# Attention a in a hybrid block: weight splits spread over places, norm statistics in the opening, gated queries and keys moved, keys turned sooner

## The chip, the core and the metric

The kernel is one program on one core of a Trainium2 chip. The metric is the device time of that core in microseconds. The kernel before took 3039.88 us (median of 3 runs, 3036.0 to 3043.31).

## The reference, cut to what matters

Four stages with a residual each: attention a, a ternary feed-forward layer, attention b, the feed-forward layer again. The change is in attention a alone (and in the norm helper that all stages share).

```python
x = x + attn_a(layernorm(x)); x = x + ffn(layernorm(x))
x = x + attn_b(layernorm(x)); x = x + ffn(layernorm(x))      # x is [4, 512, 512]

def attn_a(h, Wq, Wk, Wv, Wo):        # 16 query heads, 4 key/value heads, D = 128
    q, k, v = h @ Wq, h @ Wk, h @ Wv  # k also makes the gates
    qs, ks = softmax(q, -1), softmax(k, -1)
    gl = log_sigmoid(k) / 16
    S = S * exp(gl_t) + ks_t v_t^T;  o_gla = qs_t S          # linear attention over time
    y = softmax(causal(rot(q) rot(k)^T / sqrt(D))) v          # softmax attention
    return (0.5 * y + 0.5 * o_gla) @ Wo
```

## The kernel before

A float32 operand is kept as two float32r tiles, `hi` and `lo`, and a product is three matmuls (`products`). To split a tile, ScalarE (ACT) copies it to `hi` and VectorE (DVE) subtracts `hi` from the source to get `lo`. Everything that TensorE (PE) reads in this stage has gone through both engines in that way.

Attention a runs in 64 steps, `s` = 0 to 63: 4 key/value heads `i`, each over 4 batches of 4 row tiles (128 rows). Step `s` finishes tile `s % 4` of batch `s // 4 % 4` for head `s // 16`. A span is 4 steps, one batch of one head. The loop starts at `s` = -7, so that norms, keys and queries run ahead; `k, r = part(s)` says which span's keys are being prepared in the step and at which of their four stages `r` it is: `r` 0 and 1 project keys and values, `r` 2 makes gates, `r` 3 turns (transposes) keys. With `s % 4`, `r` is 3, 0, 1, 2 for `s % 4` = 2, 3, 0, 1.

Each engine's program is written out by hand as one loop over `s`; semaphores (`Tally`) carry every dependence. No engine passes an instruction that waits, so the order written in each block is the order of the work. On PE a step is: `turn_queries(s+1)`, `turn_probs` for 4 heads with `project_q(s+2)` and `scores(s+1)` between, `project_out(s-1)`, `turn_gated(s+1)`, keys or gates by `r`, `linear(s+1)`, `weigh_values(s)`. The transposes share two PSUM banks (`t_bank`), so a transposition waits until the one two turns back has been read by DVE: `turn_probs(s, 1)` (L847) waits for DVE's `qt_lo` (L1185), and `turn_queries` (L808) after a step with `r` 3 waits for DVE's `kt_lo` (L1167), the next transposition for `kgt_lo` (L1169).

The pieces of the weights of a head (2 of `wkv`, 4 of `wq`, 4 of `wo`, each 128x512) come by DMA from SP's queue into two stage slots in turn; a piece is fetched when DVE has made `lo` of the piece two before it (L641 waits for `s_wlo`). `pieces_of(s)` says at the end of which step pieces are split, by `t` = `s + 7 - 16 i`:

```python
return {0: [(i, "kv", 0)], 1: [(i, "kv", 1)], 4 if i > 0 else 3: [(i, "q", p) for p in range(4)],
        7: [(i, "o", p) for p in range(4)]}.get(t, [])
```

So ACT (L952) and DVE (L1120) split all four of `wq` or `wo` in one go, ahead of the next step's `turn_queries`. The layer norm's statistics are made for four tiles at a time, in four columns that are used again: tiles 0 to 3 first, then at the end of the steps in `measured = {-5: 1, 0: 2, 4: 3}`. ACT takes their square root, which needs another function table (`ACT_TABLE_LOAD`), and loads the table for exp and log back.

GpSimd (POOL) rotates queries (L685, L689, L694) and keys (L700, L702, L706), normalises probabilities (L712) and splits the diagonal blocks (L718). DVE's `gated_queries` (L1180) and `gated_keys` (L1156) are four instructions each, over operands in SBUF.

## Time and profile before

| | |
|---|---|
| median of 3 runs | 3039.88 us |
| profiled execution | 3042.91 us, its span 3040.7 us, mean granted clock 0.961 |
| attention a in that span | 0 to about 1143 us |
| PE, DVE, ACT, POOL busy | 92%, 62%, 46%, 23% of the span |

"Busy" is the time in which an engine runs an instruction; for PE it has matmuls at either of its two clocks in it. A row of the timeline has start, duration, engine, line of the program, operation, tile written and tiles read, shapes, count, and in brackets the idle time before it and who ended it. A step's start is taken as the first of the four transpositions of `aa_rot` on PE (L808).

### The profile page before, as it was taken

The page shows a single profiled execution, that of the slowest core. Times are in us where ns is not written, and L with a number is a line of the kernel's source. Part 1 is how long each engine was busy: PE and PEld are TensorE (multiplying, and loading weights), DVE is VectorE, ACT ScalarE, POOL GpSimd, SP SyncE. Part 2 cuts the span into 40 slices and gives each one's busy share as a digit, 9 for nine tenths or more (in the row PEclk, how much of TensorE's full clock was granted, in tenths as well). Part 3 has the DMA queues.
Part 4 walks back from the last instruction along what each step waited for, and adds up shares of the span by engine and source line. Part 5 has one row for each costly group of instructions (what it writes and reads, how often), then busy time and mean ns, then how long its engine had stood idle before and what let it go on. Part 6 is the DMA issues. An engine that isn't in the chain of part 4 may idle for free. (4 is left out here: it accounts for less than half of the span.)

```text
span 3040.7 us, 44677 instructions
## 1 busy us (share of the span) xinstructions
PE 2788.6 (92%) x15405; PEld 2361.4 (78%) x15405; DVE 1881.3 (62%) x3808; ACT 1392.0 (46%) x3377; POOL 703.2 (23%) x660
## 2 busy tenths in 40 slices
PE   5889899899989993999689999999999999998999
PEld 5677787778877872888567888888888888886887
DVE  5677677666766766443266667666766666665432
ACT  4566566555655655232144444444444444443321
POOL 2455455455545540000111201010101010000000
PEclk8999999999999995999789999999999999999999
DMA  4113212212222104000201202020202020003000
GB/s 156 70 60 114 74 59 67 80 64 76 78 70 84 49 1 192 37 1 1 66 1 37 68 1 56 1 56 1 56 1 56 1 55 3 1 1 114 15 18 25
DMA packets 73006, 149.45 MB, mean 49 GB/s; under 512 B 6304, under 2 KB 39632, under 8 KB 72528
## 3 DMA queue, kind: packets, MB, share of 16 engines
q1 hardware_dynamic: 72784, 146.59, 15.5%
q8 instruction: 127, 2.08, 0.3%
q14 instruction: 95, 0.78, 0.1%
HBM read 125.33 MB, written 21.23 MB: 48 GB/s over the span
## 5 line engine op out<-in xcount | busy, mean ns | idle before, releaser
L1616 ACT ACTIVATE ab_prob<-psum,ab_ng 128x512 f32<-128x512 f32 x256 | 176.3, 689 | 225.1 <-DVE ab_ng L1710 221.8
L1622 ACT ACTIVATE ab_pt_hi<-psum 128x512 fp32r<-128x512 f32 x256 | 139.7, 596 | 187.0 <-PE psum L1502 186.7
L84 PE MATMUL psum<-ab_xt_hi,ab_w_hi 128*128 128x512 f32 x512 | 204.4, 399 | 10.4 <-DVE ab_xt_lo L154 4.5
L1437 POOL TENSOR_TENSOR ab_w_lo<-ab_w_raw,ab_w_hi 128x1024 fp32r<-128x1024 f32 x16 | 40.2, 2516 | 740.0 <-ACT ab_w_hi L1592 740.0
L84 PE MATMUL psum<-aa_wq_hi,aa_xs 128*128 128x512 f32 x512 | 199.5, 436 | 7.3 <-DVE aa_wq_lo L1120 6.5
L712 POOL TENSOR_SCALAR aa_prob<-aa_prob,aa_ri 128x128 f32<-128x128 f32 (+3 forms) x256 | 134.5, 537 | 308.8 <-DVE aa_ri L1201 308.8
L84 PE MATMUL psum<-ab_xt_hi,ab_w_lo 128*128 128x512 f32 x512 | 204.2, 399 | 0.0
L84 PE MATMUL psum<-ab_xt_lo,ab_w_hi 128*128 128x512 f32 x512 | 202.4, 395 | 0.0
L1433 POOL TENSOR_TENSOR ab_w_raw<-ab_w_raw,ab_w_sc 128x1024 f32<-128x1024 f32 x32 | 76.6, 2392 | 517.2 <-DMA ab_w_sc<-in_wq_scales 347.3
L1724 DVE TENSOR_TENSOR ab_pt_lo<-psum,ab_pt_hi 128x512 fp32r<-128x512 f32 x256 | 164.5, 683 | 47.6 <-ACT ab_pt_hi L1622 47.5
L1034 ACT ACTIVATE aa_prob<-psum,aa_mx 128x128 f32<-128x128 f32 (+3 forms) x256 | 132.7, 524 | 126.0 <-DVE aa_mx L1195 125.6
L1707 DVE TENSOR_REDUCE ab_mx<-psum 128x1 f32<-128x512 f32 x256 | 175.7, 687 | 2.4 <-PE psum L84 1.3
L84 PE MATMUL psum<-ab_w_hi,ab_xt_hi 128*128 128x256 f32 x512 | 147.3, 288 | 14.3 <-POOL ab_w_lo L1437 9.7
L84 PE MATMUL psum<-ab_pt_hi,ab_v_hi 128*128 128x256 f32 x512 | 149.0, 291 | 8.1 <-DVE ab_pt_lo L1724 8.0
L84 PE MATMUL psum<-ab_w_hi,ab_xt_lo 128*128 128x256 f32 x512 | 147.1, 287 | 0.0
L84 PE MATMUL psum<-ab_w_lo,ab_xt_hi 128*128 128x256 f32 x512 | 147.1, 287 | 0.0
L84 PE MATMUL psum<-ab_pt_lo,ab_v_hi 128*128 128x256 f32 x512 | 144.5, 282 | 0.0
L84 PE MATMUL psum<-ab_pt_hi,ab_v_lo 128*128 128x256 f32 x512 | 144.1, 281 | 0.0
L1718 DVE TENSOR_SCALAR ab_prob<-ab_prob,ab_ri 128x512 f32<-128x512 f32 x256 | 138.4, 541 | 9.1
L1502 PE MATMUL psum<-g_ident,ab_prob 128*128 128x128 f32 x1024 | 137.1, 277 | 4.6 <-DVE ab_prob L1718 4.5
L84 PE MATMUL psum<-ffn_xt_hi,wt_a 128*128 128x512 f32 x352 | 139.8, 397 | 1.4 <-DVE ffn_xt_lo L154 1.4
L84 PE MATMUL psum<-ffn_xt_hi,wt_b 128*128 128x512 f32 x352 | 139.5, 396 | 1.4 <-DVE ffn_xt_lo L154 1.4
(249 smaller groups left out, 8693.1 us busy)
## 6 DMA issues: line engine op xcount, KB each, us to landing
aa_xs<-xt_dram SPq DMA_DIRECT2D x112, 512.0 KB, 3.9
w_dram<-wt_a SPq DMA_DIRECT2D x1, 8448.0 KB, 23.4
xt_dram<-aa_xs SPq DMA_DIRECT2D x16, 512.0 KB, 2.9
wt_b<-w_dram SPq DMA_DIRECT2D x9, 768.0 KB, 10.4
qz_raw<-in_w SPq DMA_DIRECT2D x2, 2816.0 KB, 18.8
aa_stage<-in_Wo SPq DMA_DIRECT2D x16, 256.0 KB, 2.7
ab_w_raw<-in_wq_codes SPq DMA_DIRECT2D x8, 512.0 KB, 3.7
ab_w_sc<-in_wq_scales SPq DMA_DIRECT2D x32, 128.0 KB, 5.9
```

Of the source, the lines that this page charges most:

```text
L84: ins = pe.matmul(out, lhs, rhs, start=fresh and n == 0, stop=n == len(terms) - 1, skip_group_check=True)
L712: po.tensor_scalar(prob[:, h, 0:wide(n)], prob[:, h, 0:wide(n)], ri[:, h:h + 1], 1.0, ALU.mult, ALU.mult).then_inc(s_norm.sem)
L1034: ac.activation(prob[:, h, 0:wide(n)], b_sc[:, h % 2, 0:wide(n)], ACT.Exp, bias=mx[:, h:h + 1], accum_out=rs[:, h:h + 1]).then_inc(s_exp.sem)
L1433: po.tensor_tensor(w_raw[:, n, :], w_raw[:, n, :], w_sc[:, :], ALU.mult).then_inc(s_mul.sem)
L1437: po.tensor_tensor(w2[1][:, n, :], w_raw[:, n, :], f32(w2[0][:, n, :]), ALU.subtract).then_inc(s_wlo_vo.sem)
L1502: ins = pe.transpose(b_t[t % 2][:, j * P:(j + 1) * P], prob[:, t % 2, j * P:(j + 1) * P], g.ident[:, :])
L1616: ac.activation(prob[:, t % 2, :], b_sc[t % 2][:, :], ACT.Exp, bias=ng[:, t:t + 1], scale=SCALE, accum_out=rs[:, t:t + 1]).then_inc(s_exp.sem)
L1622: ac.activation(pt[0][:, :, t * P:(t + 1) * P], b_t[t % 2][:, :].rearrange("p (j t) -> p j t", j=TPB), ACT.Copy).then_inc(s_thi.sem)
L1707: ve.reduce_max(mx[:, t:t + 1], b_sc[t % 2][:, :], AX_X).then_inc(s_mx.sem)
L1718: ve.tensor_scalar(prob[:, t % 2, :], prob[:, t % 2, :], ri[:, t:t + 1], None, ALU.mult).then_inc(s_norm.sem)
L1724: ve.tensor_tensor(pt[1][:, :, toks], b_t[t % 2][:, :].rearrange("p (j t) -> p j t", j=TPB), f32(pt[0][:, :, toks]), ALU.subtract).then_in ...
```

## The change

Four edits, all in attention a. (1) `pieces_of` takes a place in the step as well, 0 to 4, and both engines call `split_weights(s, place)` at five places. For `i` > 0 the pieces of `wq` are split at places 2, 3 and 4 of the step with `r` 2 and at place 0 of the next, those of `wo` at place 4 of step 16i and at places 0, 1 and 2 of step 16i+1; of head 0, `wq` goes in one go at place 3 of step -3. (2) The norm keeps statistics of all 16 tiles, without the waits that guarded the shared columns; those of tiles 8 to 15 are made in step -4, their roots in step -3. (3) In a step with `r` 2 `gated_queries` is left out and done early in the next one, where `gated_keys` moves later. (4) The keys are turned ahead of `linear` on PE; ACT and DVE copy `kt` ahead of their last softmax and linear work, and `kgt` behind it.

```diff
     def statistics(self, ve, i, x):
-        t = i % TPB
-        ve.wait_ge(self.s_mv.sem, self.s_mv.at(i - TPB))
-        ve.bn_stats(self.st[:, t, :], x).then_inc(self.s_st.sem)
+        ve.bn_stats(self.st[:, i, :], x).then_inc(self.s_st.sem)
         ve.wait_ge(self.s_st.sem, self.s_st.at(i))
-        ve.wait_ge(self.s_sd.sem, self.s_sd.at(i // TPB - 1))
-        ve.wait_ge(self.s_xn.sem, self.s_xn.at(i - TPB))
...
-        measured = {-5: 1, 0: 2, 4: 3}
...
-        def pieces_of(s):
+        def pieces_of(s, place):
...
+            if i == 0 and (t, place) == (4, 3):
+                return [(i, "q", p) for p in range(4)]
+            return {(0, 4): [(i, "kv", 0)], (1, 4): [(i, "kv", 1)],
+                    (4, 2): [(i, "q", 0)] if i > 0 else [], (4, 3): [(i, "q", 1)], (4, 4): [(i, "q", 2)] if i > 0 else [],
+                    (5, 0): [(i, "q", 3)] if i > 0 else [],
+                    (7, 4): [(i, "o", 0)], (8, 0): [(i, "o", 1)], (8, 1): [(i, "o", 2)], (8, 2): [(i, "o", 3)]
+                    }.get((t, place), [])
...
             def _(pe):
...
+                    if r == 3:
+                        turn_keys(k)
                     if has(s + 1):
                         linear(s + 1)
-                    if r == 3:
-                        turn_keys(k)
...
             def _(ac):
...
+                def turn_gated_keys(k):
                     ac.wait_ge(s_tk.sem, s_tk.at(k, 1))
+                    ac.wait_ge(s_lin.sem, s_lin.at(k * TPB - 1))
                     ac.activation(kgt[0][:, :], t_bank("k", k, 1)[:, :], ACT.Copy).then_inc(s_kgthi.sem)
...
                     if has(s):
                         turn_probs(s, 0)
+                    split_weights(s, 0)
...
                     if has(s):
                         turn_probs(s, 1)
+                    split_weights(s, 1)
...
+                    split_weights(s, 2)
                     if 0 <= s + 7 < TILES:
                         norm_high(s + 7)
...
                     if has(s + 2):
                         exp_q(s + 2)
+                    split_weights(s, 3)
+                    if r == 3:
+                        turn_keys(k)
                     if has(s + 1):
                         exponentials(s + 1, (2, 3))
...
                     if r == 3:
-                        turn_keys(k)
-                    for x in pieces_of(s):
-                        split_weights(*x)
-                    if s in measured:
-                        norm.deviations(ac, measured[s])
+                        turn_gated_keys(k)
+                    split_weights(s, 4)
+                    for q in {-5: (1,), -3: (2, 3)}.get(s, ()):
+                        norm.deviations(ac, q)
+                    if s in (-5, -3):
                         ac.preload_act_table_set("natural_log_exp_and_others")
...
             def _(ve):
...
+                    if part(s - 1)[1] == 2 and has(s + 1):
+                        gated_queries(s + 1)
+                    split_weights(s, 0)
...
                     if has(s):
                         turn_probs(s, 1)
-                    if r == 3:
-                        gated_keys(k)
+                    split_weights(s, 1)
...
                     if has(s + 1):
                         row_sums(s + 1, (0, 1))
+                    if r == 3:
+                        gated_keys(k)
...
+                    if s == -4:
+                        measure(2)
+                        measure(3)
...
-                    if has(s + 2):
+                    if has(s + 2) and r != 2:
                         gated_queries(s + 2)
                     if r == 3:
-                        turn_keys(k)
-                    for x in pieces_of(s):
-                        split_weights(*x)
...
+                        turn_gated_keys(k)
+                    split_weights(s, 4)
+                    if s == -5:
+                        measure(1)
```

DVE, from the later part of step 13 (`r` 2) to the start of step 14 (`r` 3), before. `aa_wq_lo` is the split of the next head's query weights, `aa_qe` written by L1180 is `gated_queries`, `aa_ke` by L1156 `gated_keys`.

```order
L1190 TENSOR_TENSOR aa_qgt_lo<-psum,aa_qgt_hi 128x512
L1251 TENSOR_TENSOR g_x_res<-g_x_res,psum 128x512
L1195 TENSOR_REDUCE aa_mx<-psum 128x2
L1142 COPY aa_decay<-psum 128x8
L1145 TENSOR_TENSOR aa_fsum<-aa_decay 128x3
L1147 TENSOR_SCALAR aa_gsum<-psum 128x512
L1207 TENSOR_TENSOR aa_lin<-psum,aa_keep 128x512
L1175 RECIPROCAL aa_qinv<-aa_qsum 128x4
L1180 SCALAR_TENSOR_TENSOR aa_qe<-aa_qe,aa_qinv,aa_grow 128x128 x4
L1120 TENSOR_TENSOR aa_wq_lo<-aa_stage,aa_wq_hi 128x512 x4
L1185 SCALAR_TENSOR_TENSOR aa_qt_lo<-psum,aa_qt_hi 128x512
```

The same stretch now, from the split of the state on.

```order
L1128 TENSOR_TENSOR aa_wq_lo<-aa_stage,aa_wq_hi 128x512
L1201 TENSOR_TENSOR aa_qgt_lo<-psum,aa_qgt_hi 128x512
L1262 TENSOR_TENSOR g_x_res<-g_x_res,psum 128x512
L1128 TENSOR_TENSOR aa_wq_lo<-aa_stage,aa_wq_hi 128x512
L1206 TENSOR_REDUCE aa_mx<-psum 128x2
L1151 COPY aa_decay<-psum 128x8
L1154 TENSOR_TENSOR aa_fsum<-aa_decay 128x3
L1156 TENSOR_SCALAR aa_gsum<-psum 128x512
L1218 TENSOR_TENSOR aa_lin<-psum,aa_keep 128x512
L1128 TENSOR_TENSOR aa_wq_lo<-aa_stage,aa_wq_hi 128x512
L1196 SCALAR_TENSOR_TENSOR aa_qt_lo<-psum,aa_qt_hi 128x512
```

Three of the four splits stand between other work of step 13, the fourth comes in step 14, and the four multiplications of `gated_queries` no longer stand ahead of `qt_lo`.

DVE in the second half of step 14 (`r` 3), now, up to the next step's `qt_lo`.

```order
L1212 RECIPROCAL aa_ri<-aa_rs 128x2
L1161 RECIPROCAL aa_kinv<-aa_ksum 128x4
L1165 SCALAR_TENSOR_TENSOR aa_ke<-aa_ke,aa_kinv,aa_gsum 128x128 x4
L1241 SCALAR_TENSOR_TENSOR aa_state<-aa_state,aa_factor,psum 128x128
L1247 SCALAR_TENSOR_TENSOR aa_state_lo<-aa_state,aa_factor,aa_state_hi 128x128
L1201 TENSOR_TENSOR aa_qgt_lo<-psum,aa_qgt_hi 128x512
L1262 TENSOR_TENSOR g_x_res<-g_x_res,psum 128x512
L1206 TENSOR_REDUCE aa_mx<-psum 128x2
L1176 TENSOR_TENSOR aa_kt_lo<-psum,aa_kt_hi 128x512
L1218 TENSOR_TENSOR aa_lin<-psum,aa_keep 128x512
L1186 RECIPROCAL aa_qinv<-aa_qsum 128x4
L1191 SCALAR_TENSOR_TENSOR aa_qe<-aa_qe,aa_qinv,aa_grow 128x128 x4
```

`gated_keys` (L1165) now stands between the row sums and the state, where before it stood ahead of the maximum of the queries; `kt_lo` stands ahead of `aa_lin`, and `kgt_lo` follows the last row.

## Rows read from the trace of the kernel before

**Rows 1.** The page: busy time, share of the span, instructions.
```profile
PE 2788.6 (92%) x15405; PEld 2361.4 (78%) x15405; DVE 1881.3 (62%) x3808; ACT 1392.0 (46%) x3377; POOL 703.2 (23%) x660
```
**Rows 2.** PE's waits in attention a: total us, times, longest.
```profile
PE psum L847 <- DVE aa_qt_lo L1185: 59.9, 29, 11.4
PE psum L808 <- DVE aa_kt_lo L1167: 11.7, 16, 3.6
PE psum L84 <- DVE aa_qgt_lo L1190: 9.3, 12, 1.2
```
**Rows 3.** Windows, one step each: length; busy PE, PEld, DVE, ACT, POOL; clock; DMA.
```profile
78.12:108.54 30.42, 17.97 (x86) 15.00 (x85) 20.90 (x47) 17.61 (x46) 12.44 (x12) 0.78 0.27 100
158.54:181.15 22.61, 16.81 (x87) 14.15 (x86) 17.88 (x42) 14.74 (x41) 12.44 (x12) 0.85 0.16 63
311.84:336.36 24.52, 17.73 (x88) 14.13 (x86) 17.93 (x39) 13.41 (x36) 9.18 (x10) 0.93 0.21 65
582.10:608.22 26.12, 18.79 (x87) 15.03 (x86) 17.91 (x39) 13.37 (x36) 9.14 (x10) 0.87 0.18 60
366.91:388.92 22.01, 16.34 (x82) 13.74 (x81) 15.33 (x33) 13.59 (x41) 12.04 (x12) 0.84 0.29 96
638.77:661.39 22.62, 16.91 (x83) 14.29 (x81) 15.37 (x33) 13.58 (x41) 12.07 (x12) 0.85 0.29 94
437.75:452.73 14.98, 14.62 (x83) 12.36 (x82) 12.46 (x29) 11.18 (x37) 10.87 (x11) 1.00 0.28 103
452.73:470.86 18.13, 16.18 (x87) 12.95 (x86) 16.09 (x35) 11.31 (x32) 9.40 (x10) 1.00 0.09 29
661.39:678.56 17.17, 15.98 (x87) 12.97 (x86) 15.07 (x34) 11.31 (x32) 8.07 (x9) 1.00 0.09 31
516.36:536.22 19.86, 16.61 (x87) 12.79 (x86) 17.81 (x36) 11.60 (x33) 9.23 (x10) 1.00 0.04 14
```
**Rows 4.** Timeline of ACT, end of step 0.
```profile
84.93 1.29 ACT L952 ACTIVATE aa_wo_hi<-aa_stage 128x512 fp32r<-128x512 f32 x2 [2.80 <-DMA aa_stage<-in_Wo]
90.49 1.28 ACT L1114 ACT_TABLE_LOAD   x1
```
**Rows 5.** Timeline of DVE, end of step 0.
```profile
86.86 0.69 DVE L116 BATCH_NORM_STATS2 aa_ln_stats<-g_x_res 128x6 f32<-128x512 f32 x1
```
**Rows 6.** DMA issues in attention a: KB each, median us to landing.
```profile
aa_stage<-in_Wo SPq DMA_DIRECT2D x16, 256.0 KB, 2.7
g_x_res<-in_hidden_states SPq DMA_DIRECT2D x3, 1024.0 KB, 10.6
aa_stage<-in_Wq SPq DMA_DIRECT2D x12, 256.0 KB, 3.2
```
**Rows 7.** Timeline of DVE, end of step 13.
```profile
318.58 1.48 DVE L1120 TENSOR_TENSOR aa_wq_lo<-aa_stage,aa_wq_hi 128x512 fp32r<-128x512 f32 x2 [3.18 <-ACT aa_wq_hi L952]
```
**Rows 8.** Timeline of PE, step 22 (`r` 3) and the start of step 23.
```profile
455.81 0.41 PE L847 MATMUL psum<-g_ident,aa_prob 128*128 128x128 f32 x2 [0.77 <-DVE aa_qt_lo L1185]
466.35 0.50 PE L84 MATMUL psum<-aa_qgt_hi,aa_kgt_hi 128*128 128x512 f32 x1 [0.59 <-DVE aa_qgt_lo L1190]
470.86 0.63 PE L808 MATMUL psum<-g_ident,aa_rot 128*128 128x128 f32 x4 [0.59 <-DVE aa_kt_lo L1167]
471.46 0.30 PE L847 MATMUL psum<-g_ident,aa_prob 128*128 128x128 f32 x1
```
**Rows 9.** Timeline of DVE, steps 21 and 22.
```profile
452.89 2.18 DVE L1180 SCALAR_TENSOR_TENSOR aa_qe<-aa_qe,aa_qinv,aa_grow 128x128 f32<-128x128 f32 x4
...
464.58 1.10 DVE L1236 SCALAR_TENSOR_TENSOR aa_state_lo<-aa_state,aa_factor,aa_state_hi 128x128 fp32r<-128x128 f32 x1 [0.47 <-ACT aa_state_hi L1055]
...
468.74 1.14 DVE L1180 SCALAR_TENSOR_TENSOR aa_qe<-aa_qe,aa_qinv,aa_grow 128x128 f32<-128x128 f32 x4
```
**Rows 10.** Timeline of POOL, steps 21 and 22.
```profile
452.96 1.43 POOL L706 TENSOR_TENSOR aa_krot<-aa_krot,aa_turn 128x512 f32<-128x512 f32 x1
...
464.25 1.29 POOL L718 TENSOR_TENSOR aa_pt_lo<-aa_lin,aa_pt_hi 128x512 fp32r<-128x512 f32 x1 [1.55 <-ACT aa_pt_hi L1048]
```
**Rows 11.** Timeline of DVE, step -4.
```profile
29.30 0.42 DVE L1162 TENSOR_TENSOR aa_v_lo<-psum,aa_v_hi 128x256 fp32r<-128x256 f32 x1 [4.47 <-ACT aa_v_hi L970]
```

More of the change, by code:

```diff
@@ L1117, in _, with split_weights @@
             def _(ve):
-                def split_weights(i, w, p):
-                    ve.wait_ge(s_whi.sem, s_whi.at(i, w, p))
-                    ve.tensor_tensor(piece(w, p, 1), raw_piece(i, w, p), f32(piece(w, p, 0)), ALU.subtract).then_inc(s_wlo.sem)
+                def split_weights(s, place):
+                    for i, w, p in pieces_of(s, place):
+                        ve.wait_ge(s_whi.sem, s_whi.at(i, w, p))
+                        ve.tensor_tensor(piece(w, p, 1), raw_piece(i, w, p), f32(piece(w, p, 0)),
+                                         ALU.subtract).then_inc(s_wlo.sem)
                 def max_q(m):
@@ L1251, in join, with measure @@
                     ve.tensor_tensor(x, x, b_q[:, :], ALU.add).then_inc(s_add.sem)
+                def measure(q):
+                    ve.wait_ge(s_x[TPB + q - 1].sem, 16)
+                    for t in range(q * TPB, q * TPB + TPB):
+                        norm.statistics(ve, t, x_tile(g, t))
                 ve.memset(g.ones[:, :], 1.0)
@@ L1301, in _ @@
                         scaled_state(s + 1)
+                    split_weights(s, 2)
                     if 0 <= tile < TILES:
```

57 lines of the change are left out of this document (27 added, 30 removed).

## Prediction

> **What bounds the kernel now.** I read the page first: PE is busy for 92% of the span [rows 1], so a change can only give back PE's idle time and the time that PE runs at the lower clock. The list of PE's waits in attention a then names who makes it idle: DVE's `qt_lo`, 59.9 us over 29 waits, one of them 11.4 us; `kt_lo` adds 11.7 us, `qgt_lo` 9.3 us [rows 2]. Then I took the steps one by one as windows [rows 3]. An undisturbed step with `r` 2 lasts 14.98 us with 14.62 us of PE work, one with `r` 3 18.13 us with 16.18 us, both at clock 1.00. Against them stand eight long steps: step 1 (`r` 2, behind the splits of `wo` and statistics) 30.42 us; step 5 (behind statistics) 22.61 us; the three steps behind the later splits of `wo` 22.0 to 22.6 us; the three behind those of `wq` (`r` 3) 24.5 to 26.1 us. The granted clock falls to 0.78 to 0.93 in them: after the long idle stretch, matmuls start at the lower of the two levels, 1.2 GHz. A smaller one, 19.86 us, follows the splits of `wkv`, three times.
>
> Why they are long is in ACT's and DVE's rows. The third piece can only be fetched when DVE is done with the first, so both engines stand while a DMA lands (ACT 2.80 us [rows 4], DVE 3.18 us [rows 7]; a fetch takes 2.7 to 3.2 us to land [rows 6]). Behind them in their queues stand `qt_hi` and `qt_lo`, for which PE waits. Statistics add four pairs on DVE (0.69 us and a small one) and two table loads of 1.28 us on ACT [rows 4, 5].
>
> **The change part by part.** Times are from the profiled execution, 3042.9 us (span 3040.7 and 2.2 around it).
>
> *Statistics.* Those behind steps 0 and 4 go. Step 5 then is an ordinary one: 22.61 - 14.98 = 7.6 us. They are paid in the opening: 8 pairs of some 0.8 us, 6.4 us on DVE at the end of step -4. There DVE stands idle for 4.47 us ahead of `v_lo` [rows 11], so `v_lo` comes about 2 us late; the input they read is issued in three 1 MB loads that take 10.6 us to land [rows 6] and is there by then. Against it, the four `wq` splits of head 0 no longer stand ahead of the gate work, whose chain over POOL and PE is what the opening waits for: 4 x 0.6 = 2.4 us less in front of it. Two more roots and two table loads, 3.2 us on ACT at the end of step -3, fall where ACT waits for the gate sums. I count 2 us gained; the bounds are 6 us lost (all of DVE's added work bare) and 4 us gained.
>
> *Splits of `wo`, heads 1 to 3.* Before: 22.4 us on average, 7.4 us over 14.98; but the step after is 17.17 us instead of 18.13 [rows 3], so one split cost 6.5 us. After: one piece (0.6 us on each engine) stands ahead of `qt_lo`, 0.4 us of it bare beyond the wait that is there; the second stands behind `qt_lo` while the third's fetch waits for the first only, so it lands some 5 us into the step, and ACT, which comes to it after 4 us, stands for about 1.4 us ahead of the copy of the queries; this and 3 splits' work push the softmax chain and `qgt_lo` behind PE by about 2. I leave 2.5 us: gain 4.0 each, 12 in all. Bounds of what is left: 0 and 6.5.
>
> *Step 1.* The same splits for head 0 with statistics, 30.42 - 14.98 = 15.4 us. Its first piece lands 2.7 us into the step (this fetch waits for the last norm tile, which the change doesn't move), so `qt_hi` still comes 2 us late: I leave 2.5 + 2 = 4.5 us, gain 11. Bounds of the rest: 2 and 7.4, the price of the later ones.
>
> *Splits of `wq`, heads 1 to 3.* Before: 25.4 us on average against 18.13, 7.3 us each. After, in the step with `r` 2, the first stands behind DVE's state, the second ahead of the maximum of heads 2 and 3, while POOL rotates queries and keys nearly without a break. There DVE loses time: a DVE instruction over SBUF operands that meets a POOL one ends only when that has ended. The row is `gated_queries`, 2.18 us in the tail of a step with `r` 2 beside POOL's L706 of 1.43 us, and 1.14 us where POOL is idle [rows 9, 10], 1.04 us for one meeting; `state_lo` at 1.10 us meets L718 likewise. With about 1 us for each of two meetings the maximum moves 2.5 us later, the last exponentials and the third split follow, and `qt_lo` is ready 4.4 us into the next step instead of the 2.3 us at which PE asks for it: 2.1 us. The fourth split stands behind `gated_queries` there, and PE's fourth quarter of `project_q` waits 1.9 us for it. I leave 4.0 us, gain 3.3 each, 10 in all. Bounds of the rest: 1 and 7.3.
>
> *Splits of `wkv`.* Their places stay, but the tail of a step with `r` 2 loses `gated_queries` (2.3 us of DVE). Of 19.86 - 18.13 = 1.7 us, I count 1.2 gained, three times: 3.6 (bounds 0 and 1.7).
>
> *An ordinary span.* `qt_lo` in a step with `r` 3 no longer waits for `gated_queries`, so PE's 0.77 us gap [rows 8] goes, and DVE saves its meeting with L706. Late next is the chain behind it. `gated_queries` now fills the pause before the queries' copy, 1.4 us; the maxima can start with the scores, some 2 us sooner. But `gated_keys`, 1.3 us if free, then starts about 9 us into the step, just when POOL starts L718 and two normalisations: one or two of its four instructions are blocked, about 1 us. Then state, `state_hi`, `qgt_hi`, `qgt_lo`: `qgt_lo` ends 13.4 to 13.8 us into the step; before it was 13.56 (465.61 + 0.68 - 452.73). PE now needs it for the second key transposition, 0.3 us sooner than `linear` did, so a wait of 0.5 to 1 us stays. `kt_lo` is early now and the 0.59 us gap at the next step's start goes, but the transposition after it waits for `kgt_lo`, which still stands behind `gated_queries`: 18.2 to 18.6 us, against 18.73 before (471.46 - 452.73). Gain 0.1 to 0.5 a span; I take 0.3, and 14 spans give 4 us. Bounds a span: 1.95 gained (all three gaps) and 3.1 lost (three more blocked instructions, below).
>
> **Sum.** 7.6 + 2 + 12 + 11 + 10 + 3.6 + 4 = 50 us; 3042.9 - 50 = 2993. The profiled execution was 3.0 us over the median of the runs, so the median to expect is 2990. Attention b and the feed-forward stages keep their programs; that their clock stays as it is, I assume.
>
> **Rivals.** *A: the splits stay dear.* The two engines meet a busy POOL at nearly every new place, and late fetches stall ACT inside a step instead of at its end. For it: POOL is busy 12.0 us of the long steps. Against it: a stall inside a step has other PE work to hide it. With 5 us left at each of seven splits, the three groups give 4.5 + 10.4 + 7 = 22 instead of 33, and with nothing from ordinary spans 3042.9 - 35 - 3 = 3005. Chance 0.2.
>
> *B: the ordinary span opens up.* Step 34, in which `gated_queries` met no POOL work, is 17.17 us instead of 18.13 [rows 3]; if moving it gives that everywhere and the later `gated_keys` costs nothing, 0.96 us a span instead of 0.3 is 9 us more, and with the splits hidden to 1.5 us each another 13: 2990 - 22 = 2968. Against it: `gated_keys` goes where L718 runs. Chance 0.16.
>
> *C: slower, by the lock.* All four instructions of the moved `gated_keys` are blocked by one POOL instruction each, L718, two of L712 and a rotation that has slipped: 3 more than before at 1.04 us is 3.1 us in each of 16 spans, 50 us, and the second key transposition, `linear` and `weigh_values` all stand behind it. That only cancels the gain; from 3.5 us a span on, the kernel is slower by over 0.2%, say 3050. For it: one blocked instruction a group is in the trace. Against it: in the group of 2.18 us one instruction of four was blocked and the others were not, and L718 starts only when the group is under way. Chance 0.02.
>
> The Trainium skill has a rule that speaks for C (SBUF — State Buffer, "Who interferes with whom"): the port pair that VectorE and GpSimd share is an exclusive lock, and whoever comes second is blocked for the rest of the other's instruction, not slowed by a share. By it, C's 3.1 us a span is what four separate meetings cost, and one meeting what the sum has. The trace agrees with the rule where it shows a meeting, at 2.18 against 1.14 us for the group; how many meetings the new place brings, no row of before shows.
>
> *D: nothing comes of it*, because PE's long waits were only put down to `qt_lo`: 3040. Rows 3 speak against it, as the long steps are exactly the ones with the pieces. Chance 0.02.
>
> **How the numbers follow.** The forecast, a gain of 38 to 62 us, has 0.6. The range runs from rival B to just beyond A: 2968 to 3009; beyond lie C, D and the tails. What this measurement can tell from no change is about 0.2%, 6 us. Faster takes the forecast, A and B and most of the tails: 0.96; the same 0.02; slower 0.02.
>
> **What would show it.** Step 5 about 15 us long; step 1 about 19.5; the steps behind `wq` about 22, with gaps of about 2 us each ahead of `turn_probs(s, 1)` and in `project_q`, and a clock of 1.00; the steps behind `wo` about 17.5; PE's total wait for `qt_lo` down from 59.9 to under 20 us; a blocked instruction (1.4 us instead of 0.35) in most groups of `gated_keys`; ordinary steps with `r` 3 near 17 us, with a short wait on the key transposition and one for `kgt_lo`. It is wrong if the clock still falls in the steps with splits, if an ordinary pair of steps with `r` 2 and 3 (14.98 + 18.13 us now) changes by more than 1.5 us, or if the opening is over 3 us later.

## The result and the profile after

| | before | changed |
|---|---|---|
| median | 3038.4 us (4 runs, 3036.0 to 3043.3) | 3010.97 us (4 runs, 3007.99 to 3017.03) |
| ratio, 95% interval | 1 | 0.9913 [0.99, 0.9925] |
| profiled span, mean granted clock | 3040.7 us, 0.961 | 3008.3 us, 0.967 |
| end of attention a in it | 1142.8 us | 1114.6 us |

The change is faster, by 0.9%. The forecast was 2990 us with a range from 2968 to 3009; the time lies 21 us above the forecast and 2 us outside the range. Of the predicted 50 us attention a gave 28.2. The stages behind it, whose programs are the same, took 4 us less in this execution (1893.7 against 1897.9 us); in the twelve profiles of the experiments they took 1894 to 1899 us, so these 4 us are spread, not gain.

PE is still the busy engine; compare [rows 1].

```profile
PE 2774.8 (92%) x15405; PEld 2355.8 (78%) x15405; DVE 1878.6 (62%) x3808; ACT 1386.1 (46%) x3375; POOL 706.0 (23%) x660
```

PE's waits of 0 to 1120 us in the changed kernel, with total, times and longest. They answer to [rows 2].

```profile
PE psum L797 <- DVE aa_qgt_lo L1201: 21.5, 13, 1.7
PE psum L84 <- DVE aa_wo_lo L1128: 13.1, 4, 3.4
PE psum L844 <- DVE aa_kgt_lo L1180: 13.0, 14, 0.9
PE psum L844 <- DVE aa_qt_lo L1196: 12.1, 19, 1.8
PE psum L84 <- DVE aa_wq_lo L1128: 5.0, 4, 1.6
```

The wait for `qt_lo` fell from 59.9 to 12.1 us, as forecast. But three waits took over that are not among the large ones of before: the second key transposition (L797) for `qgt_lo`, 13 times; `project_out` for the last piece of `wo`, four times, 3.4 us at most; and the transposition of the probabilities for `kgt_lo`, 14 times.

Windows of one step each (columns as in [rows 3]): steps 1, 5, 14, 17, 33, 22 and 23 of the changed kernel.

```profile
74.44:97.35 22.91, 17.30 (x87) 14.03 (x85) 18.56 (x37) 14.26 (x43) 13.25 (x12) 0.93 0.37 133
147.92:164.42 16.50, 15.21 (x87) 12.75 (x86) 15.03 (x32) 11.65 (x38) 11.72 (x12) 1.00 0.22 86
294.95:316.04 21.09, 16.65 (x87) 13.02 (x86) 17.82 (x38) 12.91 (x37) 9.95 (x10) 1.00 0.18 63
347.52:370.93 23.41, 19.01 (x83) 15.86 (x81) 16.44 (x32) 13.14 (x41) 12.97 (x12) 0.78 0.26 91
615.88:636.69 20.81, 16.43 (x83) 13.69 (x81) 16.17 (x32) 13.14 (x41) 12.69 (x12) 0.92 0.28 102
434.78:452.19 17.41, 15.77 (x88) 13.07 (x86) 14.50 (x32) 10.63 (x31) 9.07 (x10) 1.00 0.09 31
452.19:470.36 18.17, 17.23 (x108) 14.95 (x106) 10.16 (x24) 8.62 (x27) 8.41 (x9) 1.00 0.21 69
```

The two groups of splits came out differently. Step 14, behind the first pieces of `wq`, is 21.09 us at clock 1.00 where it was 24.52 at 0.93; steps 17 and 33, behind those of `wo`, are 23.41 and 20.81 us at clocks of 0.78 and 0.92, about what they were. An ordinary step with `r` 3 (22) is shorter, 17.41 us, but the one behind it (23) is 18.17 us, where the same step of before was 17.22 us. Here is the whole account, from the step starts of the two traces (attention a ends with its last matmul); "missed by" is positive where less came than forecast.

| part | before | changed | change | forecast | missed by |
|---|---|---|---|---|---|
| up to the start of step 0 | 65.45 | 61.77 | -3.7 | -2 | -1.7 |
| step 1 | 30.42 | 22.91 | -7.5 | -11 | 3.5 |
| step 5 | 22.61 | 16.50 | -6.1 | -7.6 | 1.5 |
| steps 17, 33, 49 (`wo`) | 67.2 | 65.0 | -2.2 | -12 | 9.8 |
| steps 14, 30, 46 (`wq`) | 76.2 | 63.3 | -12.9 | -10 | -2.9 |
| steps 10, 26, 42 (`wkv`) | 58.6 | 54.5 | -4.1 | -3.6 | -0.5 |
| all other steps | | | +8.3 | -4 | 12.3 |
| attention a | 1142.8 | 1114.6 | -28.2 | -50 | 22 |

(The forecast for `wo` had the steps behind those three in it.) Two things make up the miss, about half each: the splits of `wo`, with step 1 (13.3 us), and all other steps (12.3 us). The experiments went after these two. Each timed result below is a median of 4 or 5 runs beside 7 or 8 runs of the kernel before on the same chip; the ratios compare them.

### The profile page after: what moved, and what is told of

It reads as the page before. It is cut to its first block and busy times, and to the rows that moved or that the text cites. A ratio compares the mean times of both kernels' runs of the same rounds, so it can differ in the third digit from the quotient of the medians.

```text
span 3008.3 us, 44588 instructions
## 1 busy us (share of the span) xinstructions
PE 2774.8 (92%) x15405; PEld 2355.8 (78%) x15405; DVE 1878.6 (62%) x3808; ACT 1386.1 (46%) x3375; POOL 706.0 (23%) x660
## 5 line engine op out<-in xcount | busy, mean ns | idle before, releaser
L709 POOL TENSOR_SCALAR aa_prob<-aa_prob,aa_ri 128x128 f32<-128x128 f32 (+3 forms) x256 | 137.6, 549 | 261.4 <-DVE aa_ri L1212 261.1
L84 PE MATMUL psum<-aa_wq_hi,aa_xs 128*128 128x512 f32 x512 | 192.5, 420 | 5.8 <-DVE aa_wq_lo L1128 5.0
L84 PE MATMUL psum<-ab_w_hi,ab_xt_hi 128*128 128x256 f32 x512 | 147.3, 288 | 13.8 <-POOL ab_w_lo L1460 9.6
L1763 DVE TENSOR_TENSOR g_x_res<-g_x_res,psum 128x512 f32<-128x512 f32 x128 | 88.0, 688 | 83.7 <-PE psum L84 83.0
```

The costliest lines, as they stand in the source:

```text
L84: ins = pe.matmul(out, lhs, rhs, start=fresh and n == 0, stop=n == len(terms) - 1, skip_group_check=True)
L709: po.tensor_scalar(prob[:, h, 0:wide(n)], prob[:, h, 0:wide(n)], ri[:, h:h + 1], 1.0, ALU.mult, ALU.mult).then_inc(s_norm.sem)
L1763: ve.tensor_tensor(x, x, bank(use)[:, :], ALU.add).then_inc(s_pj.sem)
```

## Why the splits of `wo` gave so little

In step 33 PE stands ahead of the fourth head's product in `project_out` (PE's timeline) until DVE has made the fourth low piece (the DVE rows; all three views are of the changed kernel, the last row is ACT's high half of the piece).

```profile
629.61 0.72 PE L84 MATMUL psum<-aa_wo_hi,aa_o_hi 128*128 128x512 f32 x1 [3.38 <-DVE aa_wo_lo L1128]
...
626.80 1.08 DVE L1247 SCALAR_TENSOR_TENSOR aa_state_lo<-aa_state,aa_factor,aa_state_hi 128x128 fp32r<-128x128 f32 x1 [0.47 <-ACT aa_state_hi L1056]
627.80 1.75 DVE L1128 TENSOR_TENSOR aa_wo_lo<-aa_stage,aa_wo_hi 128x512 fp32r<-128x512 f32 x1
...
626.67 0.61 ACT L950 ACTIVATE aa_wo_hi<-aa_stage 128x512 fp32r<-128x512 f32 x1
```

The fourth piece is at place 2, behind the split of the state on both engines. It is ready 629.55 - 615.88 = 13.7 us into the step. PE wants it 3.4 us earlier, since `project_out` of step 16i stands in this very step, ahead of the scores of heads 2 and 3. **Theory W**: this one piece costs nearly all that the other three places gain. **Rival**: the other pieces push the softmax chain, as the prediction said, and the wait moves on.

**Experiment e1_wo3** gives the piece a place of its own, right behind the last `turn_probs` on both engines.

```diff
-  (8, 1): [(i, "o", 2)], (8, 2): [(i, "o", 3)]
+  (8, 1): [(i, "o", 2)], (8, 5): [(i, "o", 3)]
@@ scalar
                         turn_probs(s, 3)
+                    split_weights(s, 5)
                     if has(s + 1):
                         exponentials(s + 1, (0, 1))
@@ vector
                         turn_probs(s, 3)
+                    split_weights(s, 5)
                     if has(s):
                         add_diag(s)
```

> The changed kernel with one piece moved: the fourth piece of wo is split before the diagonal blocks (ACT after turn_probs(s, 3), DVE after turn_probs(s, 3)) instead of after the state. Theory W (PE's 3.4 us wait in project_out is for this piece alone, and the clock falls behind it): the wait falls under 0.8 us, the three steps 16i+1 go from 20.8 to 23.4 us to 17 to 18 us, step 1 loses 2 us; total 12 to 16 us under the changed kernel, about 2997 us. Rival (DVE's chain holds PE anyway, the wait moves to qgt_lo or the next step): under 4 us.

Measured: 2996.3 us (2995.0 to 2998.1), ratio 0.9852 [0.9834, 0.987]. The window of step 33, and PE's waits in it:

```profile
607.97:624.27 16.30, 14.74 (x82) 12.43 (x81) 14.49 (x31) 12.80 (x40) 10.65 (x11) 1.00 0.37 130
PE psum L844 <- DVE aa_qt_lo L1197: 1.0, 1, 1.0
PE psum L84 <- DVE aa_qgt_lo L1202: 0.5, 1, 0.5
```

The wait is gone, the clock is 1.00 in all three steps (step 17 is 16.30 us as well), and together they fell from 65.0 to 48.9 us, below the 17 to 18 us each that were expected; the steps behind them grew by 0.4 us each. Attention a ends at 1098.4 us, 16.2 earlier. Theory W holds: with this piece in time, the splits cost 1.3 us over an ordinary step and 0.4 in the one behind it, together less than the 2.5 us that the prediction left for them.

**Experiment e6_wo_back** splits all four pieces at the end of step 16i again, with everything else as changed.

```diff
-  (7, 4): [(i, "o", 0)], (8, 0): [(i, "o", 1)], (8, 1): [(i, "o", 2)], (8, 2): [(i, "o", 3)]
+  (7, 4): [(i, "o", p) for p in range(4)]
```

> The changed kernel with the four pieces of wo split together at the end of the step again, as before; all else as changed. It shows what the four places of wo, as they were chosen, brought. The prediction had 12 us for heads 1 to 3 and 11 us in step 1, the latter with the statistics, which alone gave 5.7 us there. Theory: since the late fourth piece takes back what the earlier three give, the steps behind wo (23.4, 20.8, 20.8 us in the changed kernel) are 22 to 22.6 us as before, with one wait of 5.7 us for qt_lo instead of one of 3.4 and one of 1.0; the kernel is within 4 us of the changed one, 3009 to 3014. Rival: the splits at four places did bring their 4 us a head, and something else in these steps takes it: 3020 or more.

Measured: 3018.0 us (3012.5 to 3021.7), ratio 0.9914 [0.9894, 0.9935]. The changed kernel has 0.9913, so the times show no difference; in the trace attention a ends 5.2 us later (1119.8 us). Steps 1, 17, 33 and 49:

```profile
73.74:99.99 26.25, 17.53 (x87) 14.52 (x85) 17.61 (x37) 14.62 (x43) 12.45 (x12) 0.87 0.32 113
350.18:372.63 22.45, 16.64 (x82) 14.01 (x81) 15.39 (x32) 13.59 (x41) 12.07 (x12) 0.85 0.28 95
617.56:639.59 22.03, 15.99 (x83) 13.37 (x81) 15.68 (x32) 13.60 (x41) 11.70 (x12) 0.85 0.29 96
884.51:907.66 23.15, 17.36 (x82) 14.73 (x81) 15.31 (x32) 13.58 (x41) 12.18 (x12) 0.85 0.27 91
```

Steps 17, 33 and 49 sum to 67.6 us, against 65.0 in the changed kernel. So splitting `wo` at the four places that were chosen brought 2.6 us in heads 1 to 3 and 3.3 us in step 1; with the fourth piece in time, as in e1_wo3, it brings 18.7 and 5.5 us, of which the steps behind take back 1.2 and 1.5. The 3.3 us of step 1 are of one trace each: in the five kernels that have the places of the changed one, step 1 is 21.3 to 25.1 us.

## Statistics alone

**Experiment e9_statistics_alone** has the norm statistics in the opening and nothing else of the change.

```diff
+            return {(0, 4): [(i, "kv", 0)], (1, 4): [(i, "kv", 1)],
+                    (4 if i > 0 else 3, 4): [(i, "q", p) for p in range(4)],
+                    (7, 4): [(i, "o", p) for p in range(4)]
+                    }.get((t, place), [])
... (turn_keys, gated_keys and gated_queries as before)
```

> Only the norm statistics are moved to the opening; the splits of all weight pieces and all three span edits stand as before. By the prediction's terms: step 5 7.6 us shorter, the opening some 1 to 2 us better or none, and of step 1 the part that the statistics cost, up to 8 us (30.42 us against 22.4 us for the later steps behind wo without statistics): 12 to 17 us faster than before, 3025 to 3029. The splits then make up the rest of the changed kernel's 28 us. Rival: the statistics are most of the 28 us, since the clock also recovers in step 1 and the step behind it: 3015 to 3018, and the splits at their new places brought about 5 us only.

Measured: 3029.35 us, ratio 0.9969 [0.9951, 0.9988]; attention a ends at 1130.0 us, 12.9 earlier. Steps 1 and 5:

```profile
78.62:103.33 24.71, 17.12 (x87) 14.11 (x86) 17.68 (x39) 14.63 (x43) 12.40 (x12) 0.86 0.32 120
153.32:169.83 16.51, 15.21 (x86) 12.74 (x85) 15.03 (x32) 11.68 (x38) 11.72 (x12) 1.00 0.20 78
```

Step 5 is 16.51 us, as in the changed kernel: 6.1 us gained, not 7.6, since waits of 0.9 and 0.4 us (for `qt_lo` and for DVE's copy of the input) stay in it that a later step with `r` 2 doesn't have at this size. The 12.9 us lie in the range that was expected (12 to 17), and the rival, most of the 28 us from statistics, falls. Step 1 gives 5.7 us. The opening did not gain (step 0 starts at 65.9 us, against 65.5).

## The ordinary spans

The waits of an ordinary pair of steps with `r` 3 and 0 (22 and 23), before and changed:

```profile
PE psum L847 <- DVE aa_qt_lo L1185: 0.8, 1, 0.8
PE psum L84 <- DVE aa_qgt_lo L1190: 0.6, 1, 0.6
PE psum L808 <- DVE aa_kt_lo L1167: 0.6, 1, 0.6
```
```profile
PE psum L797 <- DVE aa_qgt_lo L1201: 1.6, 1, 1.6
PE psum L844 <- DVE aa_kgt_lo L1180: 0.9, 1, 0.9
```

The prediction named both of the new waits. It had the first at "0.5 to 1 us", and the transposition that waits for `kgt_lo` at 18.2 to 18.6 us after the start of step 22; it comes at 18.95 (453.73 - 434.78). Ahead of the first wait the moved `gated_keys` runs into POOL. The group in step 22 of the changed kernel, on DVE's and POOL's timelines, and the same group by its single instructions (minimum, median and maximum in ns):

```profile
443.78 3.10 DVE L1165 SCALAR_TENSOR_TENSOR aa_ke<-aa_ke,aa_kinv,aa_gsum 128x128 f32<-128x128 f32 x4
444.06 1.29 POOL L715 TENSOR_TENSOR aa_pt_lo<-aa_lin,aa_pt_hi 128x512 fp32r<-128x512 f32 x1 [0.49 <-ACT aa_pt_hi L1049]
445.32 1.43 POOL L709 TENSOR_SCALAR aa_prob<-aa_prob,aa_ri 128x512 f32<-128x512 f32 x2
L1165 DVE SCALAR_TENSOR_TENSOR aa_ke<-aa_ke,aa_kinv,aa_gsum x4: 352/774/1435, 443.8 to 446.1; 128x128 f32<-128x128 f32 x4
```

Free, four such instructions take 1.14 us [rows 9]. Here they take 3.10: one free, one behind L715, and two of 0.77 us, one behind each L709. The prediction counted "one or two of its four instructions", about 1 us, for this; it is 1.96 us.

**Experiments e2_keys_back, e3_turn_back, e4_span_as_before and e5_only_queries** undo, in this order, the move of `gated_keys`; the sooner turning of the keys; all three span edits; and `gated_keys` and the turning together. Theory K behind e2_keys_back was that the place of `gated_keys` is to blame for the wait at L797, theory T behind e3_turn_back that turning the keys sooner costs more than it gives.

```diff
@@ e2_keys_back (vector)
                     split_weights(s, 1)
+                    if r == 3:
+                        gated_keys(k)
...
                         row_sums(s + 1, (0, 1))
-                    if r == 3:
-                        gated_keys(k)
@@ e3_turn_back (tensor; scalar and vector likewise)
-                    if r == 3:
-                        turn_keys(k)
                     if has(s + 1):
                         linear(s + 1)
+                    if r == 3:
+                        turn_keys(k)
@@ e4_span_as_before: both, and (vector)
-                    if part(s - 1)[1] == 2 and has(s + 1):
-                        gated_queries(s + 1)
...
-                    if has(s + 2) and r != 2:
+                    if has(s + 2):
                         gated_queries(s + 2)
@@ e5_only_queries: e2_keys_back and e3_turn_back together
```

> The changed kernel with gated_keys back where it was (DVE, after turn_probs(s, 1)). Theory K (in its new place it meets three POOL instructions, which pushes state and qgt_lo and so the second key transposition): PE's wait of 1.65 us there falls under 0.9 us, ordinary steps with r 3 from 17.4 to about 16.7 us, total 8 to 12 us under the changed kernel. Rival (DVE is full in these steps, its place does not matter): within 3 us.

> The changed kernel with the turning of keys back (PE linear first, ACT and DVE kt and kgt together at the end of the step). Theory T (turned sooner, the second transposition waits for qgt_lo before linear does, and kgt_lo then stands alone behind gated_queries, 0.93 us in the next step): the sum of both waits, 2.58 us a span now, becomes about 1.8 us, total 8 to 12 us under the changed kernel. Rival (the chain through DVE ends at the same time in either order): within 3 us.

> All three edits of the ordinary span undone (gated_queries, gated_keys, turning of keys as before); statistics and places of the splits as in the changed kernel. If the three edits together cost the 0.22 us a span that the two traces show (18.13 to 17.41 and 17.22 to 18.17), this is 3 us under the changed kernel, about 3008 us. If they were needed by the splits (which stand in the same steps), the steps behind wq get longer by over 1 us each, and it is not faster.

> The changed kernel with two of its three span edits undone: gated keys and the turning of the keys stand where they stood before, only the gated queries behind a span's gates are moved. Compare with the kernel in which all three are undone (3010.1 us; steps with r 3 18.13, the steps behind them 17.22 us). Theory 1 (the gain of the queries' move is real and was eaten by turning the keys sooner, which left the step behind with a wait of 0.93 us for kgt_lo): the 0.77 us wait for qt_lo in the step with r 3 goes, that step is 17.3 to 17.6 us, the next 17.2, and the kernel about 8 us faster than that one, 3000 to 3004. Rival 2 (the chain over gated queries, state_lo and qgt_lo to linear decides, and a wait at linear takes the place of the one for qt_lo): r 3 stays at 18.0 to 18.2, 3009 to 3011.

| kernel | median, ratio and interval | steps with `r` 3 | next | `wq` steps | attention a ends |
|---|---|---|---|---|---|
| before | | 17.2 to 19.3, mean 18.0 | 17.2 | 24.5 to 26.1 | 1142.8 |
| changed | 3010.97, 0.9913 | 17.4 | 18.16 | 21.1 | 1114.6 |
| e2_keys_back | 3008.4, 0.9889 [0.9874, 0.9905] | 17.45 | 18.16 | 19.3 | 1108.1 |
| e3_turn_back | 3024.1, 0.9942 [0.9921, 0.9964] | 18.6 to 19.5 | 17.2 | 22.2 to 23.1 | 1127.9 |
| e4_span_as_before | 3010.1, 0.9894 [0.9877, 0.9911] | 17.2 to 19.3, mean 18.2 | 17.2 | 19.7 | 1109.9 |
| e5_only_queries | 3013.1, 0.9912 [0.9894, 0.993] | 18.6 | 17.2 | 19.8 | 1114.2 |

(The steps with `r` 3 are the seven that have no pieces near them, in heads 1 to 3.)

With all three undone the kernel is as fast as the changed one (the intervals of the ratios overlap, and its attention a ends 4.7 us earlier): the three span edits together bring nothing, and all of the gain is from splits and statistics. The splits didn't need the edits either: the steps behind `wq` are 19.7 us without them and 21.1 with them. Putting the keys' turning back alone is worse, attention a ends 13.3 us later, which neither of its theories had, so theory T falls. Putting `gated_keys` back takes the wait at L797 from 1.6 to 0.5 us, as theory K has it, and yet the ordinary step isn't shorter (17.45 us, where K had 16.7). The waits of that pair of steps (18 and 19) in e2_keys_back:

```profile
PE psum L844 <- DVE aa_kgt_lo L1180: 0.9, 1, 0.9
PE psum L84 <- ACT aa_prob L1035: 0.5, 1, 0.5
PE psum L797 <- DVE aa_qgt_lo L1201: 0.5, 1, 0.5
PE psum L813 <- DVE aa_pt_lo L1226: 0.3, 1, 0.3
```

The time of one wait reappears as two small ones earlier in the step, for the exponentials and for `pt_lo`: with `gated_keys` early on DVE, the maxima and `pt_lo` behind it are late; with it late, `qgt_lo` is. DVE's chain of this step is as long either way: `qgt_lo` is done 14.05 us into step 18 of e2_keys_back (380.06 - 366.01) and 14.01 us into step 22 of the changed kernel (448.79 - 434.78), since in e2_keys_back the group takes 3.21 us ahead of the maxima, and `state_lo` then meets L715 (1.11 us instead of 0.35). Attention a does end 6.5 us earlier with this edit: 7.3 us come in the steps behind `wq` (21.1 to 19.3 us) and the ones behind those (18.16 to 17.6 us), and the others take 0.8 back. Moving the queries alone (e5) is the same again: its 0.8 us wait for `qt_lo` goes, 0.5 and 0.3 us come at the exponentials and `pt_lo`, and the wait for `qgt_lo` at `linear` grows from 0.6 to 0.8. The steps with `r` 3 are 18.6 us, longer than either of its theories had them; the rival (18.0 to 18.2 us, no gain) was the nearer one.

The other wait, for `kgt_lo` in the next step, doesn't hang on the place of `gated_keys`: it is 0.9 us in both. From `qgt_lo` to `kgt_lo` DVE has no pause (448.10 to 453.58 us in the changed kernel). Ahead of `kgt_lo` stand `gated_queries` on DVE and, for its high half, the last exponentials on ACT. The next runs take these away.

## Toward a better version

**e7_wo3_keys** is e1_wo3 and e2_keys_back together. **e8_queries_later** adds that the `gated_queries` of `r` 3 move as well. **e10_wq3_first** adds to e8 that the last piece of `wq` is split ahead of `gated_queries`. **e11_kgt_between** adds to e10 that ACT copies `kgt_hi` between two exponentials. **e12_best** is e11 without the edit of e10.

```diff
@@ e8_queries_later (vector)
-                    if part(s - 1)[1] == 2 and has(s + 1):
+                    if part(s - 1)[1] in (2, 3) and has(s + 1):
                         gated_queries(s + 1)
...
-                    if has(s + 2) and r != 2:
+                    if has(s + 2) and r < 2:
@@ e10_wq3_first (vector)
+                    split_weights(s, 0)
                     if part(s - 1)[1] in (2, 3) and has(s + 1):
                         gated_queries(s + 1)
-                    split_weights(s, 0)
@@ e11_kgt_between, e12_best (scalar, exponentials)
                                       accum_out=rs[:, h:h + 1]).then_inc(s_exp.sem)
+                        if between is not None and h == pair[0]:
+                            turn_gated_keys(between)
```

> Two edits together that were tried alone: the fourth piece of wo at a place of its own (2996.3 us alone, 45.0 us below the kernel before) and gated keys back at their place of before (2.6 us below the changed kernel alone). If the one shortens only the steps behind wo and the other only those behind wq, as their traces showed, the sum holds: 0.984 of the kernel before, about 2.5 us below the first alone, 2993 to 2995; steps 14, 30, 46 19.3 us, ordinary steps with r 3 17.45. If they share a wait, it stays at 2996.

> The kernel of e7_wo3_keys, and the gated queries of the steps with r 3 (0.35 us x 4 and a reciprocal, 1.3 us on DVE), which stand ahead of kgt_lo, are moved behind turn_probs(s, 0) of the next step as those of the steps with r 2 are. Theory: kgt_lo then starts as soon as kgt_hi is done, 0.47 us sooner, and the wait of 0.93 us in the next step falls to 0.4 to 0.5: 14 to 16 times 0.45, 6 to 7 us faster than e7_wo3_keys, 2987. Rival: the moved group runs beside POOL's work in the next step and pushes values(k, 0), the maximum and the chain behind, and that step gets a new wait: no gain, or up to 1 us a span lost (3000 and more).

> The kernel of e8_queries_later (2984.5 us), with the fourth piece of wq split ahead of the moved gated queries on DVE instead of behind them, in the three steps 14, 30, 46. Theory: project_q's wait of 1.54 us for wq_lo there is DVE's 1.3 us of gated queries ahead of it: it falls to about 0.3, the steps from 19.25 to about 18.2: 3 us faster, 2981.5. Rival: linear's wait of 0.90 and later ones grow by the same amount, no change: 2984.

> The kernel of e10_wq3_first, and ACT copies the turned gated keys (kgt_hi, 0.59 us) between the exponentials of heads 2 and 3 of a step with r 3 instead of behind them, so that kgt_lo on DVE can stand about 0.6 us sooner. Theory (the rest of the wait at turn_probs, 0.57 us in each step with r 0, hangs on ACT's queue): the wait goes, those steps are 17.2 instead of 17.8 us, 14 to 16 times 0.5 us: 7 to 8 us faster than e10_wq3_first, about 2974. Rival: kgt_hi waits for linear there and delays the last exponential and the queries' copy qt_hi behind it, and the wait comes back as one for qt_lo: no gain, or up to 0.6 us lost a span.

> What the earlier runs point to, put together: the changed kernel with the fourth piece of wo at a place of its own, gated keys back, the gated queries of r 3 moved too, kgt_hi between the exponentials of heads 2 and 3, and the fourth piece of wq behind the gated queries as in the changed kernel (so e11_kgt_between without the edit of e10_wq3_first). Theory: that edit cost 2.05 us in each of steps 14, 30, 46 through a new wait for pt_lo; without it these steps are 19.25 us again, while the steps behind them stay at 17.1: 6 us below e11_kgt_between, whose ratio was 0.9805, so 0.9785. Rival: the two edits hang together (kgt_hi earlier pushes qt_lo or wq_lo behind it in these steps), the steps stay at 21 and the ratio at 0.9805.

| kernel | median, ratio and interval | steps with `r` 0 | `wq` steps | attention a ends |
|---|---|---|---|---|
| e7_wo3_keys | 2988.1, 0.9829 [0.9809, 0.9848] | 18.16 | 19.2 | 1093.2 |
| e8_queries_later | 2984.5, 0.9822 [0.9805, 0.9839] | 17.8 | 19.25 | 1086.3 |
| e10_wq3_first | 2994.5, 0.9837 [0.9823, 0.9852] | 17.8 | 21.3 | 1093.2 |
| e11_kgt_between | 2985.1, 0.9805 [0.979, 0.982] | 17.12 | 21.3 | 1086.0 |
| e12_best | 2977.45, 0.9804 [0.9788, 0.982] | 17.12 | 19.2 | 1077.8 |

e7: attention a ends 5.3 us before that of e1_wo3. The steps behind `wq` and the ones behind those give 7.3 us, the opening 1.4, and step 1 takes 2.0 back, at a clock of 0.88 instead of 1.00; the ordinary steps are the same. So the two edits add up; the ratio is 0.001 below what was expected. e8: the wait for `kgt_lo` fell from 0.9 to 0.6 us (it was expected at 0.4 to 0.5) and the step with `r` 0 from 18.16 to 17.8; in attention a 6.9 us came, 2.4 of them in step 1 by a clock of 1.00 instead of 0.88. The two medians are 3.6 us apart, and the intervals of their ratios overlap, so the gain is shown by the trace, not by the times. e11: that wait is gone altogether, the rival's wait for `qt_lo` came only in the steps 11, 27 and 43, 1.0 us. Attention a ends 7.1 us earlier than in e10. The wait in the step with `r` 0 in e8, and the window of such a step in e11, where PE is busy from end to end:

```profile
PE psum L844 <- DVE aa_kgt_lo L1181: 0.6, 1, 0.6
439.63:456.76 17.13, 17.13 (x108) 14.95 (x107) 10.36 (x26) 8.49 (x28) 8.43 (x9) 1.00 0.22 72
```

e10 went the other way. The wait for `wq_lo` fell from 1.54 to 0.55 us (0.3 was expected), but the steps became 2 us longer and those behind them 0.6. The same stretch of DVE in e8 (first two rows, with the instructions by themselves below) and in e10, and POOL in e10:

```profile
298.31 0.68 DVE L1129 TENSOR_TENSOR aa_wq_lo<-aa_stage,aa_wq_hi 128x512 fp32r<-128x512 f32 x1
...
299.44 1.14 DVE L1166 SCALAR_TENSOR_TENSOR aa_ke<-aa_ke,aa_kinv,aa_gsum 128x128 f32<-128x128 f32 x4
L1166 DVE SCALAR_TENSOR_TENSOR aa_ke<-aa_ke,aa_kinv,aa_gsum x4: 343/345/352, 299.4 to 300.2; 128x128 f32<-128x128 f32 x4
```
```profile
298.96 4.31 DVE L1166 SCALAR_TENSOR_TENSOR aa_ke<-aa_ke,aa_kinv,aa_gsum 128x128 f32<-128x128 f32 x4
L1166 DVE SCALAR_TENSOR_TENSOR aa_ke<-aa_ke,aa_kinv,aa_gsum x4: 340/1374/1452, 299.0 to 301.9; 128x128 f32<-128x128 f32 x4
298.98 1.29 POOL L682 TENSOR_TENSOR aa_rot<-aa_raw_q,aa_cos 128x512 f32<-128x512 f32 x1 [2.27 <-ACT aa_raw_q L957]
300.23 1.34 POOL L686 TENSOR_TENSOR aa_turn<-aa_raw_q,aa_sin 128x512 f32<-128x512 f32 x1
301.71 1.41 POOL L691 TENSOR_TENSOR aa_rot<-aa_rot,aa_turn 128x512 f32<-128x512 f32 x1
```

With `wq_lo` sooner PE ends `project_q` sooner, ACT copies the queries sooner, and POOL starts the rotation at 298.98 instead of 1.29 us behind the start of `gated_keys`. So three of four instructions are each blocked by one of POOL's, and the group takes 4.31 us instead of 1.14. 1.0 us is gained on PE and 3.2 are lost on DVE, and the step then waits 1.5 us for `pt_lo`. This is the mechanism of rival C, with three of four instructions blocked, in another place than the one it was forecast for.

e12 takes that edit out, and its trace shows the steps behind `wq` at 19.2 us again with those behind them at 17.0: its rival falls. The expected ratio, 0.9785, lies just below its interval; the saving of 6 us is in the steps of the trace, while the ratio, taken against another 7 runs of the kernel before, is that of e11. So the times can't tell the two apart, and e12 has the shortest attention a of all traces here. Either is 2% below the kernel before and 1% below the changed one.

## Where the prediction was right and where wrong

*Statistics*: right in the place, near in size. Step 5 is 16.5 us, not 15; `v_lo` comes 0.8 us late (30.05 instead of 29.30 us [rows 11]), not 2. The opening gained 3.7 us where 2 were forecast. Its gain comes with the `wq` splits of head 0, which no longer stand ahead of the gate work: up to step 0, e4_span_as_before and e9_statistics_alone differ in that edit alone, and start the step at 63.2 and 65.9 us. All twelve kernels with that edit start it at 59.7 to 64.5 us, the two without it at 65.5 and 65.9. The twelve are 4.8 us apart among themselves, so the sign is shown and the size isn't; the statistics by themselves brought the opening nothing.

*Splits of `wo`, heads 1 to 3, and step 1*: wrong, and the step that failed is "this and 3 splits' work push the softmax chain and `qgt_lo` behind PE by about 2". That looked at the queues of ACT and DVE only. Of the pieces of `wo` the forecast asked when each is made and what it delays, never when PE wants it: `project_out` of step 16i stands in step 16i+1, and the fourth piece is ready only 3.4 us after that. Behind the wait the clock falls (0.78 to 0.93 in these steps), which the forecast itself gave as a sign of being wrong. With this piece in time, as in e1_wo3, 16.2 us more come. Of its parts, the stall of ACT for the third piece is right: 1.4 us was forecast, 1.38 us is there. Step 33, ACT:

```profile
621.17 0.63 ACT L950 ACTIVATE aa_wo_hi<-aa_stage 128x512 fp32r<-128x512 f32 x1 [1.38 <-DMA aa_stage<-in_Wo]
```

In e1_wo3, which still has the piece at this place, PE's only waits in the step are 1.0 us for `qt_lo`, ahead of the piece, and 0.5 for `qgt_lo`. Rival A, dear splits, was the right case for `wo` (it left 5 us a split; 6.7 us are there) but with another reason, and the wrong one for `wq`. The forecast also took the step behind a split of `wo` at 17.17 us from one row; step 18 of before was 18.28 us.

*Splits of `wq`*: the size was near (21.1 us, 22 forecast; clock 1.00, as forecast), in part by luck, since of the two waits only one was right: PE's timeline of step 14 has 1.55 us in `project_q`, where 1.9 was forecast.

```profile
301.70 0.50 PE L84 MATMUL psum<-aa_wq_hi,aa_xs 128*128 128x512 f32 x1 [1.55 <-DVE aa_wq_lo L1128]
```

The 2.1 us for `qt_lo` are not there; 1.6 us at the second key transposition and 0.9 us for `aa_lin` are.

*Splits of `wkv`*: 4.1 us came, 3.6 were forecast. The 19.86 us "three times" of the forecast was read off one step: before, these steps were 19.9, 19.9 and 18.8 us.

*Ordinary spans*: wrong in the sign. The waits for `qt_lo` and at the next step's start went, and the two waits named in their place came, but larger. The chain of the forecast is there: the maxima start 2.3 us sooner (5.97 instead of 8.23 us into the step), and `gated_keys` starts at 9.0 us, just ahead of L715. The term that was mis-sized is the price of the moved `gated_keys`, 1 us forecast and 1.96 measured, since three of its four instructions were blocked where one or two were counted. So `qgt_lo` was ready 14.0 us into the step instead of 13.4 to 13.8; `kgt_lo` follows it without a pause on DVE, and its reader came 18.95 us after the span's start instead of 18.2 to 18.6, where it was 18.73 before. Putting the group back doesn't help (e2_keys_back), as the maxima are late again then; what does is to take `gated_queries` and the last exponential out from ahead of `kgt_lo` (e8, e11), which brings the steps with `r` 0 from 18.16 to 17.12 us.

A mean gain of 0.6 us in the steps with `r` 3 and a loss of 0.9 in the ones behind them make +0.3 instead of -0.3 a span; the steps behind the six with `wq` and `wkv` pieces lost as well, 0.9 and 0.65 us, which the forecast didn't count. Rival B, 17.17 us once `gated_queries` is moved, falls with e5_only_queries, where they alone are moved and the steps are 18.6 us.

## What to carry to other kernels

When a piece of work is moved later in a queue, find every reader of it and read off when each asks for it; what it stalls on its own engine and in the chain behind it is only part of the cost, and here the late reader cost 16 us for four pieces. Where an engine is busy without a pause between two events, moving a group within that stretch may only exchange one wait for others, as it did here; look for what can leave the stretch (here the gated queries, and a copy on ACT that could go between two exponentials). And before moving a group of DVE instructions over SBUF operands, look at what POOL runs there after the change, since an edit that makes something earlier elsewhere can slide POOL's work onto it.
